# A decoder layer with a selective scan: where B and C are stored and loaded, and in which units gate tiles and step sizes are computed

## What was changed

SP, after it has issued weight tile 20, waits for B and C, stores them, waits for the store, and issues the three broadcast loads before it goes on to tile 21. ScalarE no longer issues or waits for any of it, and makes the eight decays of a unit in one piece. Rows of `w_x` and of the matrix `means` are permuted so that B and C of one state lie side by side, in HBM and in `bc_all`, and one load is one contiguous stretch. The tables move some gate tiles, step sizes, gates and output tiles to the unit after or before.

```diff
--- before.py
+++ after.py
@@ -62,16 +62,19 @@
 EARLY = 3
 
 
-GATE_TILES = {2: [4], 3: [5], 4: [6], 5: [7], 7: [8], 8: [9], 9: [10, 11], 11: [12], 12: [13], 13: [14], 14: [15]}
-DT_PE = {0: 1, 4: 2, 8: 3, 12: 4}
-OUT_TILES = {**{17 + t: t for t in range(NI - 4)}, 31: NI - 4}
-SOFT_ACT = {0: 1, 4: 2, 8: 3, 12: 4}
+BC_AT = 20
+
+
+GATE_TILES = {2: [4], 3: [5], 4: [6], 5: [7], 7: [8], 8: [9], 9: [10], 10: [11], 12: [12], 13: [13], 14: [14], 15: [15]}
+DT_PE = {0: 1, 4: 2, 9: 3, 13: 4}
+OUT_TILES = {**{18 + t: t for t in range(NI - 4)}, 31: NI - 4}
+SOFT_ACT = {0: 1, 4: 2, 9: 3, 13: 4}
 LOG_ACT = {0: 1, 5: 2, 9: 3, 13: 4}
-COPY_ACT = {2: 1, 6: 2, 10: 3, 14: 4}
-STEP_DVE = {1: 1, 6: 2, 10: 3, 14: 4}
-DRIVE_DVE = {1: 1, 7: 2, 10: 3, 15: 4}
-GATE_ACT = {2: 0, 6: 1, 10: 2, 15: 3}
-GATE_DVE = {3: 0, 8: 1, 11: 2, 16: 3}
+COPY_ACT = {1: 1, 6: 2, 11: 3, 14: 4}
+STEP_DVE = {1: 1, 6: 2, 11: 3, 14: 4}
+DRIVE_DVE = {1: 1, 7: 2, 11: 3, 15: 4}
+GATE_ACT = {1: 0, 7: 1, 11: 2, 16: 3}
+GATE_DVE = {3: 0, 8: 1, 12: 2, 17: 3}
 
 CONST = {"conv_w": (0, NI * KC), "conv_b": (NI * KC, NI), "a_log": (NI * (KC + 1), NI * NS),
          "d_skip": (NI * (KC + 1 + NS), NI)}
@@ -79,7 +82,7 @@
 
 
 def decoder_layer(nc, x, ctx, ctx_t, w_in, w_out, w_x, w_dt, consts, means, w_router, b_router, e_bias, out):
-    bc_rows = nc.dram_tensor("bc_rows", (2, NS * L), F32, kind="Internal").ap()
+    bc_rows = nc.dram_tensor("bc_rows", (NS, 2 * L), F32, kind="Internal").ap()
     with ExitStack() as stack:
         def sb(name, shape):
             return stack.enter_context(nc.sbuf_tensor(name, shape, F32))
@@ -108,7 +111,7 @@
         ssm_rs = sb("ssm_rs", [SSM, 2, L])
         ts = sb("ts", [R + 1, L])
         bc = sb("bc", [SSM, L])
-        bc_all = sb("bc_all", [P, 2, NS, L])
+        bc_all = sb("bc_all", [P, NS, 2, L])
         soft = sb("soft", [P, 3, W])
         gate = sb("gate", [P, 3, W])
         sg = sb("sg", [P, NI, L])
@@ -232,6 +235,14 @@
                     sp.dma_start(wx[:, :, :], w_x).then_inc(wx_in, 16)
                 if n == 11:
                     sp.dma_start(wdt[:, :], w_dt).then_inc(wdt_in, 16)
+                if n == BC_AT:
+                    sp.wait_ge(bc_ready, 1)
+                    sp.dma_start(bc_rows.rearrange("n (s t) -> (n s) t", s=2), bc[R:SSM, :]).then_inc(bc_stored, 16)
+                    sp.wait_ge(bc_stored, 16)
+                    for c in range(1, UPS):
+                        part = bc_rows[c * NU:(c + 1) * NU, :].rearrange("n f -> (n f)")
+                        sp.dma_start(bc_all[:, c * NU:(c + 1) * NU, :, :].rearrange("p n s t -> p (n s t)"),
+                                     part.partition_broadcast(P)).then_inc(bc_in[c - 1], 16)
                 if n == CONTEXT_AT:
                     sp.dma_start(kv[:, :, :], ctx.rearrange("(c p) n -> p c n", p=SC)).then_inc(kv_in, 16)
                     sp.dma_start(kT[:, :, :], ctx_t).then_inc(kT_in, 16)
@@ -270,7 +281,7 @@
                 elif q < UPS:
                     pool.wait_ge(bc_in[q - 1], 16)
                 pool.wait_ge(scan_done, q + 1)
-                c_n = bc_all[:, 1, n0:n0 + NU, :].unsqueeze(2).to_broadcast([P, NU, ST, L])
+                c_n = bc_all[:, n0:n0 + NU, 1, :].unsqueeze(2).to_broadcast([P, NU, ST, L])
                 hc = h[:, q % STATES, :, :, :]
                 pool.tensor_tensor(hc, hc, c_n, ALU.mult).then_inc(hc_done, 1)
 
@@ -322,10 +333,6 @@
             act.wait_ge(ms_log, 1)
             act.activation(ssm_rs[:, 1, :], ssm_rs[:, 0, :], ACT.Exp, scale=-0.5).then_inc(ms_rs, 1)
 
-
-            act.wait_ge(bc_ready, 1)
-            act.dma_start(bc_rows.rearrange("s (n t) -> (s n) t", n=NS), bc[R:SSM, :]).then_inc(bc_stored, 16)
-
             def soft_abs(p):
                 act.wait_ge(z_full, p + 1)
                 act.activation(soft[:, 0, 0:dt_columns(p)], DT_BANK[p][:, 0:dt_columns(p)], ACT.Abs).then_inc(z_abs, 1)
@@ -362,7 +369,7 @@
 
             def bc_copy(s):
                 act.wait_ge(bc_full, s + 1)
-                act.copy(bc_all[:, s, 0:NU, :].rearrange("p n t -> p (n t)"), YB[:, 0:NU * L]).then_inc(bc_copied, 1)
+                act.copy(bc_all[:, 0:NU, s, :], YB[:, 0:NU * L].rearrange("p (n t) -> p n t", n=NU)).then_inc(bc_copied, 1)
 
             def decays(q, parts):
 
@@ -392,17 +399,11 @@
             bc_copy(0)
             act.wait_ge(decay_zero, 2)
             act.wait_ge(a_ready, 1)
-            decays(0, range(NU * ST // 2))
-            act.wait_ge(bc_stored, 16)
-            for c in range(1, UPS):
-                part = bc_rows[:, c * NU * L:(c + 1) * NU * L]
-                act.dma_start(bc_all[:, :, c * NU:(c + 1) * NU, :].rearrange("p s n t -> p s (n t)"),
-                              part.partition_broadcast(P)).then_inc(bc_in[c - 1], 16)
-            decays(0, range(NU * ST // 2, NU * ST))
+            decays(0, range(NU * ST))
             bc_copy(1)
             for q in range(UNITS):
                 if q < UNITS - 1:
-                    decays(q + 1, range(NU * ST // 2))
+                    decays(q + 1, range(NU * ST))
                 if q in COPY_ACT:
                     dt_copy(COPY_ACT[q])
                 if q % UPS == 1 and q >= UPS:
@@ -410,8 +411,6 @@
                 if q in SOFT_ACT:
                     soft_abs(SOFT_ACT[q])
                     soft_exp(SOFT_ACT[q])
-                if q < UNITS - 1:
-                    decays(q + 1, range(NU * ST // 2, NU * ST))
                 if q in LOG_ACT:
                     soft_log(LOG_ACT[q])
                 if q in GATE_ACT:
@@ -514,7 +513,7 @@
                 if s:
                     pe.wait_ge(bc_copied, s)
                 for n in range(NU):
-                    pick = ident[R:SSM, R + s * NS + n:R + s * NS + n + 1].to_broadcast([2 * NS, P])
+                    pick = ident[R:SSM, R + 2 * n + s:R + 2 * n + s + 1].to_broadcast([2 * NS, P])
                     last = pe.matmul(YB[:, n * L:(n + 1) * L], lhsT=pick, rhs=bc[R:SSM, :],
                                      start=True, stop=True)
                 last.then_inc(bc_full, 1)
@@ -778,7 +777,7 @@
                 i0 = ST * (sub % 2)
                 dve.tensor_tensor(drv[:, q % DRIVES, :, :, :],
                                   u[:, i0:i0 + ST, :].unsqueeze(1).to_broadcast([P, NU, ST, L]),
-                                  bc_all[:, 0, n0:n0 + NU, :].unsqueeze(2).to_broadcast([P, NU, ST, L]),
+                                  bc_all[:, n0:n0 + NU, 0, :].unsqueeze(2).to_broadcast([P, NU, ST, L]),
                                   ALU.mult).then_inc(drive_done, 1)
 
             def scan(q):
@@ -816,7 +815,7 @@
 
                     dve.wait_ge(scan_done, UNITS)
                     hc = h[:, q % STATES, :, :, :]
-                    dve.tensor_tensor(hc, hc, bc_all[:, 1, NS - NU:NS, :].unsqueeze(2).to_broadcast([P, NU, ST, L]),
+                    dve.tensor_tensor(hc, hc, bc_all[:, NS - NU:NS, 1, :].unsqueeze(2).to_broadcast([P, NU, ST, L]),
                                       ALU.mult).then_inc(last_hc, 1)
             gated(SUBS - 1)
 
@@ -897,18 +896,21 @@
 
         return w.reshape(NI, P, -1).transpose(1, 0, 2).reshape(P, -1)
 
+
+    rows = np.concatenate([np.arange(R), R + np.arange(2 * NS).reshape(2, NS).T.reshape(-1)])
     shared = {
         "w_in": a["L0_attn_W_in"].reshape(2 * NI, P, NK, P).transpose(0, 3, 2, 1).reshape(2 * NI, P, NK * P),
         "w_out": a["L0_attn_W_out"].T.reshape(NI, P, H),
-        "w_x": a["L0_attn_W_x"].reshape(SSM, NI, P).transpose(2, 1, 0),
+        "w_x": a["L0_attn_W_x"][rows].reshape(SSM, NI, P).transpose(2, 1, 0),
         "w_dt": np.concatenate([a["L0_attn_W_dt"].T, a["L0_attn_b_dt"].reshape(1, DI)], 0),
         "consts": np.concatenate([channels(a["L0_attn_conv_w"]), channels(a["L0_attn_conv_b"]),
                                   channels(a["L0_attn_A_log"]), channels(a["L0_attn_D"])], 1),
-        "means": np.kron(np.eye(SSM // NS), np.ones((NS, NS))).astype(np.float32) / NS,
+        "means": np.kron(np.ones((SSM // 2, SSM // 2)), np.eye(2)).astype(np.float32) / NS,
         "w_router": a["L0_ffn_router_weight"].reshape(E, NK, P).transpose(2, 1, 0),
         "b_router": a["L0_ffn_router_bias"].reshape(1, E),
         "e_bias": a["L0_ffn_expert_bias"],
     }
+    shared["means"][:R, :], shared["means"][:, :R] = 0.0, 0.0
     shared["means"][:R, :R] = 1.0 / R
     shared = {k: np.ascontiguousarray(w) for k, w in shared.items()}
     ctx_t = a["ctx_4096"].reshape(NCORES, SK, NK, P).transpose(0, 3, 2, 1)
```

## What the kernel has to compute

```python
def mamba(hidden):                        # hidden: 112 x 1024, one sequence per core
    x, gate = split(hidden @ W_in.T)      # 2048 channels each
    x = silu(causal_conv(x, 4 taps))
    ts, Bm, Cm = split(x @ W_x.T)         # 64, 16, 16 columns
    ts, Bm, Cm = rms(ts), rms(Bm), rms(Cm)
    dt = softplus(ts @ W_dt.T + b_dt)
    A = -exp(A_log)
    for t in range(112):                  # 2048 channels x 16 states
        state = state * exp(dt[t] * A) + (dt[t] * x[t]) * Bm[t]
        y[t] = sum over states of state * Cm[t]
    y = (y + x * D) * silu(gate)
    return y @ W_out.T
x = x + mamba(layernorm(x))
x = x + attention(layernorm(x), ctx)      # ctx: 375 x 1024
x = x + router_mix(layernorm(x))          # top 8 of 64, rows of expert_bias
```

## Where the time went without the edit

| | us |
|---|---|
| time before, median of 2 runs | 215.53 (210.89 and 220.18) |
| the profiled execution's own time | 210.38 |
| span of its slowest core | 208.6 |
| TensorE (PE) busy | 166.4 (80%) |
| VectorE (DVE) busy | 139.0 (67%) |
| ScalarE (ACT) busy | 117.0 (56%) |
| GpSimd (POOL) busy | 76.3 (37%) |
| 32 scans, L789 | 64.3, 2011 ns each |
| 32 drives, L779 | 34.2, 1069 ns each |
| 31 products with C, L275 | 64.8, 2089 ns each |

### Its profile

The page is one execution under the profiler, slowest core; times in us unless marked ns, Lnnn a source line. Parts: engine busy times, 40 slices in busy tenths (PEclk is TensorE's granted clock), DMA queues, the critical chain, the costliest instruction groups (busy, mean ns, idle before and its releaser), DMA issues. The chain is left out here.

```text
span 208.6 us, 3049 instructions; the slowest of 8 cores (205.4 to 208.6 us)
## 1 busy us (share of the span) xinstructions
PE 166.4 (80%) x1081; PEld 136.4 (65%) x1081; DVE 139.0 (67%) x189; ACT 117.0 (56%) x365; POOL 76.3 (37%) x51
## 2 busy tenths in 40 slices
PE   6699997999512039975999973999989939999983
PEld 6599997999511039964989962565545428646672
DVE  1535453444030699999749999999999999051664
ACT  2443322346191067995688989768768888122031
POOL 1001010110030056664524765757756765670000
PEclk9789999999965558997599997699999996999997
DMA  5999999999977202999867680066400000000002
GB/s 161 265 295 343 340 235 338 316 332 315 337 192 214 97 0 93 252 205 209 187 233 225 251 242 15 0 199 176 131 3 0 0 0 0 2 3 0 0 0 88
DMA packets 9800, 32.82 MB, mean 157 GB/s; under 512 B 1298, under 2 KB 2418, under 8 KB 9593
## 3 DMA queue, kind: packets, MB, share of 16 engines
q1 hardware_dynamic: 8410, 30.69, 49.9%
q10 hardware_dynamic: 1376, 1.95, 3.5%
HBM read 32.17 MB, written 0.47 MB: 156 GB/s over the span
## 5 line engine op out<-in xcount | busy, mean ns | idle before, releaser
L378 ACT ACTIVATE decay<-dt,a_neg 128x111 f32<-128x111 f32 x256 | 74.3, 340 | 27.8 <-DVE h L789 22.7
L275 POOL TENSOR_TENSOR h<-h,bc_all 128x896 f32<-128x896 f32 x31 | 64.8, 2089 | 65.4 <-DVE h L789 65.4
L789 DVE TENSOR_TENSOR_SCAN h<-decay,drv 128x896 f32<-128x896 f32 x32 | 64.3, 2011 | 7.8 <-ACT decay L378 7.8
L473 PE MATMUL shared<-xnT,wr 128*128 128x112 f32 x256 | 34.7, 293 | 12.6 <-issue 12.3
L456 PE MATMUL y<-ident,h 128*112 128x128 f32 x256 | 36.5, 296 | 9.1 <-POOL h L275 9.0
L473 PEld LDWEIGHTS shared<-xnT,wr 128*128 128x128 f32 x256 | 33.1, 209 | 13.4 <-issue 12.7
L456 PEld LDWEIGHTS y<-ident,h 128*112 128x112 f32 x256 | 32.0, 146 | 15.1 <-POOL h L275 14.0
L779 DVE TENSOR_TENSOR drv<-u,bc_all 128x896 f32<-128x896 f32 x32 | 34.2, 1069 | 10.2 <-DMA bc_all<-bc_rows 10.1
L473 PE MATMUL decay<-xnT,wr 128*128 128x112 f32 x256 | 31.7, 283 | 1.4 <-DMA wr<-w_in 1.4
L473 PEld LDWEIGHTS decay<-xnT,wr 128*128 128x128 f32 x256 | 30.8, 199 | 1.7 <-DVE xs L715 1.5
L554 PE MATMUL shared<-wr,v 128*112 128x512 f32 x64 | 31.5, 617 | 0.0
(11 more groups left out here) (123 smaller groups left out, 133.6 us busy)
## 6 DMA issues: line engine op xcount, KB each, us to landing
wr<-w_in SPq DMA_DIRECT2D x32, 512.0 KB, 16.0
wr<-w_out SPq DMA_DIRECT2D x16, 512.0 KB, 5.6
kv<-ctx SPq DMA_DIRECT2D x1, 1500.0 KB
kT<-ctx_t SPq DMA_DIRECT2D x1, 1500.0 KB, 27.2
bc_all<-bc_rows ACTq DMA_DIRECT2D x3, 448.0 KB, 15.9
wx<-w_x SPq DMA_DIRECT2D x1, 768.0 KB, 15.4
wdt<-w_dt SPq DMA_DIRECT2D x1, 520.0 KB
rw<-w_router SPq DMA_DIRECT2D x1, 256.0 KB, 11.1
```

The costliest lines, as they stand in the source:

```text
L275: pool.tensor_tensor(hc, hc, c_n, ALU.mult).then_inc(hc_done, 1)
L378: ins = act.activation(decay[q % DECAYS][:, n, i, 1:L], dt[:, tile, 1:L], ACT.Exp, scale=a_neg[:, tile, n0 + n:n0 + n + 1])
L473: last = pe.matmul(o, lhsT=w[:, k * P:(k + 1) * P], rhs=xnT[:, k, :], start=(k == 0), stop=(k == NK - 1))
L789: dve.tensor_tensor_scan(h[:, q % STATES, :, :, :].rearrange("p n i t -> p (n i t)"), D[q % DECAYS][:, 0:NU * ST * L], drv[:, q % DRIVES, ...
```

## Forecast, written ahead of the run

VectorE was taken to set the pace of the scan stage, idle before scan 1 for B and C. Sum: 210.4 - 13 (earlier scan 1) - 3 (tables) = 194.4 us; predicted 194.5, range 190 to 201.

## Timing with the edit

The kernel now needs 7.5% less time.

The changed kernel takes 194.72 us (median of 11 runs) against 210.88 us (10 runs): ratio 0.925, 95% interval 0.921 to 0.929. The profiled execution took 193.2 us, with a span of 191.4 us on its slowest core (210.38 and 208.6 before).

What follows compares the result with a forecast made beforehand.

Steps and rivals of the forecast that it cites:

- A delay in front of scan 1 moves the end one for one: Scan stage: VectorE is nearly gapless from scan 1 to the last scan, so a delay before it shifts the end equally.
- Scan 1 at about 59.5, 13 us gained: Before unit 1: drained queues and decays done near 53 start scan 1 at about 59.5 instead of 72.6, 13 us.
- the store shares the DMA engines with weight tiles: Store of B and C: issued at 48.04, loads only at 54.48, because weight tiles use the same DMA engines.
- The estimate of 2 to 3 us for the store and 5 to 6 for the first load: B and C transfers behind tile 20, engines drained: first load landed at about 56, all three by 59.
- Freeing ScalarE: Unit 0: without the wait ScalarE finishes the decays near 53 instead of 56.46, and scan 0 ends near 55.
- The tables return about 3 us: Scan stage: spreading step sizes queued behind the gate of the same unit should return about 3 us.
- The chain: Scan stage, near 101.39 and 106.91: waits come from step sizes queued behind the gate of the same unit.
- the 4 us of waits: VectorE's waits before the scan at 101.39 and the step sizes at 106.91, 4 us together.
- TensorE does not starve on the held tiles: Scan units: tiles 21 to 30 are needed some 3 us apart and each moves in under 2 us.

## Afterwards

### Why the prediction held in its numbers, and where its account was wrong

The time was predicted at 194.5 us (190 to 201) and measured at 194.72, 0.925 of before. The main cause: VectorE sets the pace of the scan stage and stood idle for B and C in front of scan 1 (the scan of unit 1; scan 0 is that of unit 0). The time from the store's issue to scan 1 fell from 23.7 to 11.4 us (medians over the cores): 8.2 us of it because SP holds back weight tiles 21 and on until B and C are on their way, 3.6 us because each load is one contiguous piece per partition. The other part is the scan stage itself, from 103.0 to 98.3 us, which the tables did.

That the forecast lies 0.2 us from the median is partly luck. The prediction took 16 us off the profiled time; between the two profiled executions the span fell by 17.2 us, and the median of the runs after lies 1.5 us above the profiled one (194.72 for 193.2), before only 0.5 (210.88 for 210.38).

- **A delay in front of scan 1 moves the end one for one: right.** In the profiled runs scan 1 came 12.9 us earlier (59.70 for 72.59), the stage behind it was 4.4 us shorter, the tail the same, and the span fell by 17.2 us.
- **Scan 1 at about 59.5, 13 us gained: right in size, its cause incomplete.** The prediction put all of it down to the queues being drained and to ScalarE being freed, and gave the layout no term. With the new tables alone store to scan 1 took 23.2 us; with the new layout added and nothing held 19.6; with SP also holding tiles 21 and on 11.4. So the hold is worth 8.2 us (the store takes 2.7 instead of 6.2, the first load 5.0 instead of 9.2) and the layout 3.6. Putting the old layout back into the changed kernel cost 3.6 us of the wait and took the ratio from 0.925 to 0.942. The step that failed is the explanation of the slow transfer by shared DMA engines alone ("the store shares the DMA engines with weight tiles"): with the old layout each load also came in pieces of 1792 bytes, half as long as those of the new one.
- **The estimate of 2 to 3 us for the store and 5 to 6 for the first load: right** (2.8 and 5.6, medians). It came from the 5.6 us in which a 512 KB tile of `w_out` lands, a load whose pieces are long, and so had the new layout in it without saying so. With the old layout and the tiles held the first load took 8.2 us. The page DMA: Bandwidth & Descriptors of the Trainium skill gives, under Anatomy of one DMA, a fixed cost of about 2.0 us for a DMA of the GpSimd path, most of it the wait until the last byte is confirmed in the target memory; by that rule a small store cannot be done at once even in drained queues. Here the store went by SP's queue and not by that path, and the trace agrees only in the order of size: from its issue to that of the loads it is 1.4 to 3.4 us over the eight cores, median 2.8.
- **Freeing ScalarE: it does bring scan 0 forward (57.67 to 52.55) but carried little.** With ScalarE issuing again and SP only holding, store to scan 1 was the same 11.4 us in the median, since on five of the eight cores the load and not the decays ends the wait. On the other three the loads are there in time and scan 0 sets the start of scan 1: 9.2 to 9.4 us after the store's issue, and 9.9 to 10.0 with ScalarE issuing. The ratio was 0.933 against 0.925, with intervals that overlap. The page DMA: Bandwidth & Descriptors of the Trainium skill says, under Issuing engines are not separate DMA queues, that DMAs started by different engines run on the same 16 DMA engines and interleave; by that rule the issuer should not change the load. The trace agrees: the first load lands after 5.0 us from ScalarE and 5.6 from SP (medians; 3.6 to 6.6 over the cores in both).
- **The tables return about 3 us: right in sign, too small.** The term of the sum was mis-sized; they gave 4.4 us behind scan 1 between the two profiles, and 2.5% (5.3 us of 209) both alone and on top of the rest. The chain was as read: the step sizes for later channels waited for the gate of the same unit, ScalarE for them, the scan for ScalarE. The prediction counted on 3 of the 4 us of waits that it had read; none of them came back elsewhere, and shorter ones went too. All waits of VectorE in the stage before, counting shorter ones than the two it named, came to 5.8 us (2.8, 1.9, 0.6 and 0.5 by what they waited for); after, 1.7 us are left (1.0, 0.5 and 0.2).
- **TensorE does not starve on the held tiles: right.** In the scan stage after the change no wait of TensorE is put down to a weight tile's DMA, on any of the eight cores; its longest on the projections, 2.31 us, is for VectorE's `u`. With the tiles held the stage is 98.3 to 98.7 us long, without the hold 98.2.
- **The metric got less than the wait.** The hold took 8.2 us off the wait but 2.4% (5.0 us) off the time. The median core's span fell by 6.1 us (197.3 to 191.2): the store was issued 0.7 us later, and the scan stage and the tail were 0.5 and 0.6 us longer; whether the hold did that is not known. The longest span fell by only 5.1 us (198.5 to 193.4), as the cores lie further apart: store to scan 1 spreads over 9.2 to 12.9 us between the cores after the change and over 22.7 to 24.6 before.

What stays open: what the issuer is worth within 1.5%; by what mechanism the old layout slows a load (it has both shorter pieces and twice as many of them); and which entries of the tables bring the gain, as they were only changed together.

### What to carry to other kernels

When a small transfer gates the engine that sets the pace, look at what is queued in front of it, what is issued beside it, and how long its contiguous pieces are; here each has a price of its own (6.5 us more for the store with six tiles in front of it on its queue; some 3.5 us more for the store and 4.2 us more for the first load when the tiles are not held; 3.6 us for pieces of 1792 instead of 3584 bytes). Holding back the bulk loads made no engine wait for a weight tile in the scan stage here. Then look at what limits next: on three cores the loads now land in time, and earlier loads would gain nothing there. Where work is slotted into a pipeline by a table, a producer and the consumer of its result in the same slot make a chain through three engines; here moving such pairs apart by a slot cut the pacing engine's waits in the stage from 5.8 to 1.7 us.

### What the runs showed of the hardware

- The length of the pieces of a broadcast load mattered well above one kilobyte: three loads of 448 KB each, in two pieces of 1792 bytes per partition or in one of 3584. Beside weight tiles the slowest of the three took 15.3 and 12.6 us from its issue to its landing; in drained queues 11.7 and 8.4 us (medians).
- The store of 14 KB (32 rows of 112 values of 4 bytes) took, up to the issue of the loads that wait for it, 2.8 us in drained queues (1.4 to 3.4 over the cores), 6.2 us on ScalarE's queue beside the tiles on SP's, and 9.3 us on SP's own queue behind six tiles (8.0 to 10.3).
- TensorE's granted clock fell to its lower level (0.50, 1.2 GHz) from 60 to 66 us after the change as well, on the core shown, after 6 us in which it was busy for 2.49 us. It cost nothing in sight, as VectorE was busy throughout. The clock does not explain the shorter scan stage either: in its first 6 us the clock was low in the kernel before (0.50 from 72 to 78 us), with the new tables alone (0.58 in the same stretch) and in the changed kernel, and the stage took 103.0, 98.2 and 98.3 us. The two stretches, with busy us and instructions of PE, PEld, DVE, ACT and POOL, the granted clock, the DMA share and GB/s:

```profile
54.00:60.00 6.00, 2.49 (x21) 2.00 (x20) 3.67 (x6) 4.58 (x17) 2.08 (x1) 0.99 0.89 234
60.00:66.00 6.00, 5.73 (x26) 5.50 (x27) 6.00 (x5) 5.32 (x17) 3.31 (x2) 0.50 0.96 317
```
